# Contracting 64 rows without zero padding in three products of a fused Mamba and expert layer

### What does this kernel compute?

```python
DM = C_ // 4            # 64
DI = 2 * DM             # 128
xs = chunks             # (4 * B, L, DM)
xz = x @ W_in.T         # W_in: (2 * DI, DM), so 64 channels are contracted
xc, z = (xz[..., :DI], xz[..., DI:])
xc = silu(causal_conv4(xc) + b_conv)
...                     # dt, B, C, the scan over L, gate by silu(z), W_outp
yn = layernorm(ym, g_norm1, b_norm1)
yn = gelu(yn @ W_fc1.T + b_fc1) @ W_fc2.T + b_fc2    # W_fc1: (256, DM)
ym = yn + skip_scale * xs
...                     # W_out, batch norm, silu, residual, then the experts
```

### What was edited?

The weights of X, Z and F lose the padding: one copy of the 64 rows lies in each half of the partitions, and the matmul reads only the half that its chunk lies in. The four products F of a pair of chunks are issued so that the row half alternates from one to the next; the order of their banks and of ScalarE's reads follows, so that the bank alternates with it. The vector operations that fold the taps into the weights become half as wide.

```diff
-_fc1 = [("F", h, m) for h in range(2) for m in range(2)]
+_fc1 = [("F", h, m) for m in range(2) for h in range(2)]
...
-        wx_s, wz_s = sb("wx_s", [P, KC, 2, P]), sb("wz_s", [P, 2, P])
+        wx_s, wz_s = sb("wx_s", [P, KC, P]), sb("wz_s", [P, P])
...
-        wf1_s, wf2_s = sb("wf1_s", [P, 2, C]), sb("wf2_s", [P, 2, DM])
+        wf1_s, wf2_s = sb("wf1_s", [P, C]), sb("wf2_s", [P, 2, DM])
...
-                            for hh in range(2):
-                                for m in range(2):
-                                    to_act(c, ("F", hh, m), [(wf1_s[:, hh, m * P:m * P + P], yn[:])])
+                            for m in range(2):
+                                for hh in range(2):
+                                    at = slice(hh * DM, (hh + 1) * DM)
+                                    to_act(c, ("F", hh, m), [(wf1_s[at, m * P:m * P + P], yn[at, :])])
...
-                            to_act(c, "X", [(wx_s[:, k, cx % 2, :], xs[:, cx // 2, k:k + T]) for k in range(KC)])
-                            to_act(c, "Z", [(wz_s[:, cx % 2, :], xs_now[:, cx // 2, :])])
+                            at = slice(cx % 2 * DM, (cx % 2 + 1) * DM)
+                            to_act(c, "X", [(wx_s[at, k, :], xs[at, cx // 2, k:k + T]) for k in range(KC)])
+                            to_act(c, "Z", [(wz_s[at, :], xs_now[at, cx // 2, :])])
...
-                                for hh in range(2):
-                                    for m in range(2):
+                                for m in range(2):
+                                    for hh in range(2):
                                         f(gl[:, hh, m, :], full(c, ("F", hh, m)), ACT.Gelu, bias=col("b_fc1", m)).then_inc(sem["ga_evac"], 1)
...
-                link(stt(wx_s[:, k], wx_once, 0.5, taps_s[:, k, :].unsqueeze(1).to_broadcast([P, 2, P]), ALU.mult, ALU.mult))
+                link(stt(wx_s[:, k, :], wx_once, 0.5, taps_s[:, k, :], ALU.mult, ALU.mult))
```

More of the change, by code:

```diff
@@ L246, in build @@
         taps_s = hy[:, 0, :].rearrange("p (k d) -> p k d", k=KC)
-        wx_once = hy[:, 1, 0:2 * P].rearrange("p (h d) -> p h d", h=2)
+        wx_once = hy[:, 1, 0:P]
         yg = sb("yg_s", [P, 2, T])
@@ L1015 @@
         L0["A_log"].reshape(UNITS, JU, NS)[:, at_d, at_n].T], 1)
-    def at_half(w):
-        o = np.zeros((P, 2, w.shape[1]), w.dtype)
-        for k in range(2):
-            o[k * DM:(k + 1) * DM, k] = w
-        return o
     W_in, Wx = L0["W_in"], L0["W_xproj"]
@@ L1034 @@
         x=g["x"].reshape(B, KT, P, PER_IMAGE, T).transpose(0, 3, 2, 1, 4).reshape(TILES, P, KT, T),
-        small=small, wx=at_half(W_in[:DI].T), taps=np.broadcast_to(L0["W_conv"].reshape(DI, KC).T, (P, KC, DI)), wz=at_half(W_in[DI:].T), wdtl=Wx[:RK], wdtr=L0["W_dt"].T,
+        small=small, wx=np.concatenate([W_in[:DI].T] * 2), taps=np.broadcast_to(L0["W_conv"].reshape(DI, KC).T, (P, KC, DI)), wz=np.concatenate([W_in[DI:].T] * 2), wdtl=Wx[:RK], wdtr=L0["W_dt"].T,
         wb=Wx[RK:RK + NS].T[:, at_n], wc=Wx[RK + NS:].T[:, at_n], wo=L0["W_outp"].T,
-        wf1=at_half(L0["W_fc1"].T), wf2=L0["W_fc2"].T.reshape(2, P, DM).transpose(1, 0, 2), wout=wout, w1=experts(FF["w1"]), w2=experts(FF["w2"]),
+        wf1=np.concatenate([L0["W_fc1"].T] * 2), wf2=L0["W_fc2"].T.reshape(2, P, DM).transpose(1, 0, 2), wout=wout, w1=experts(FF["w1"]), w2=experts(FF["w2"]),
         b2=np.concatenate([FF["b2"]] * PARTS), router=FF["router_w"].T.reshape(KT, P, NE).transpose(1, 0, 2),
```

### What does the profiler show before the change?

One profiled execution on the slowest core, in us unless ns is written; L12 is line 12 of the kernel. 1 busy time (PEld: TensorE's weight loads), 2 busy tenths in 40 slices (PEclk: granted clock), 3 DMA queues, 4 the chain that ended last, 5 costly groups with the idle time before them and its releaser, 6 DMA issues.

```text
span 6688.1 us, 52487 instructions
## 1 busy us (share of the span) xinstructions
PE 5147.3 (77%) x13698; PEld 1811.4 (27%) x13698; DVE 5172.6 (77%) x5531; ACT 4179.1 (62%) x6801; POOL 3376.8 (50%) x2532
## 2 busy tenths in 40 slices
PE   4678777777777777877877777878777777787778
PEld 1122222222222222222222222222222222222223
DVE  5887788777877777887778788778877787877782
ACT  4666666666666666666665666666666666666664
POOL 3655455555555555555545555555555455554550
PEclk8788888888888888888888888888888888888899
DMA  6765666666666666666666666566666566666670
GB/s 182 221 183 177 178 189 186 183 181 179 183 182 187 182 176 178 187 186 183 179 179 187 179 188 181 175 179 187 188 185 178 173 190 181 189 181 175 182 199 21
DMA packets 365987, 1200.64 MB, mean 180 GB/s; under 512 B 69056, under 2 KB 70112, under 8 KB 365432
## 3 DMA queue, kind: packets, MB, share of 16 engines
q1 hardware_dynamic: 365688, 1197.29, 61.5%
HBM read 1113.13 MB, written 83.89 MB: 179 GB/s over the span
## 4 chain that ended last, share of the span: by engine, by line
PE 41%; DVE 23%; ACT 21%; issue 11%; DMA 2%; SPq 1%; POOL 0%; DVEq 0%; ACTq 0%; POOLq 0%
PE ga L396 30%; DVE pa L808 12%; PE gd L416 6%; DVE hy L777 4%; ACT L701 4%; ACT L714 3%; ACT pa L594 3%; ACT hc L589 3%; PE py L388 2%; ACT ge L707 2%; DMA dd<-spill 1%; DVE za L824 1%; DMA spill<-v 1%; DVE tn_s L862 1%; PE ga L473 1%
## 5 line engine op out<-in xcount | busy, mean ns | idle before, releaser
L956 POOL TENSOR_TENSOR dd<-dd,bs 128x512 f32<-128x512 f32 x2048 | 2728.1, 1342 | 2269.5 <-DMA dd<-spill 2144.8
L808 DVE TENSOR_TENSOR_SCAN pa<-pa,state,dd 128x512 f32<-128x512 f32 x2048 | 2584.7, 1279 | 596.8 <-ACT pa L594 581.9
L594 ACT ACTIVATE pa<-dd,small_s 128x512 f32<-128x512 f32 x2048 | 1387.0, 685 | 60.5 <-DMA dd<-spill 25.3
L777 DVE TENSOR_TENSOR hy<-pa,cs 128x1024 f32<-128x1024 f32 x1024 | 1246.5, 1217 | 18.7
L396 PE MATMUL ga<-tn_s,w_s 128*128 128x512 f32 x2048 | 1160.1, 700 | 37.3 <-ACT hc L572 17.9
L416 PE MATMUL gd<-hc,w_s 128*128 128x512 f32 x2048 | 1006.7, 624 | 24.6 <-DVE hc L814 24.6
L584 ACT ACTIVATE state<-pa 128x2 f32<-128x2 f32 x1024 | 169.7, 166 | 1111.8 <-DVE hy L777 1110.6
L388 PE MATMUL py<-hy,red_s 128*32 128x512 f32 x4096 | 604.2, 662 | 278.9 <-DVE hy L777 278.9
L396 PE MATMUL ga<-xs_s,wx_s 128*128 128x512 f32 x1024 | 613.9, 755 | 208.5 <-ACT gl L630 200.7
L396 PEld LDWEIGHTS ga<-tn_s,w_s 128*128 128x128 f32 x2048 | 418.3, 221 | 663.4 <-issue 518.9
L416 PEld LDWEIGHTS gd<-hc,w_s 128*128 128x128 f32 x2048 | 387.8, 199 | 634.3 <-issue 586.3
(11 more groups left out here) (131 smaller groups left out, 5861.8 us busy)
## 6 DMA issues: line engine op xcount, KB each, us to landing
dd<-spill SPq DMA_DIRECT2D x2048, 384.0 KB, 4.2
dd<-spill SPq DMA_DIRECT2D x2048, 128.0 KB, 4.7
spill<-v SPq DMA_DIRECT2D x128, 512.0 KB
xn_s<-in_x SPq DMA_DIRECT2D x32, 512.0 KB, 8.1
x_s<-in_x SPq DMA_DIRECT2D x32, 512.0 KB, 6.2
out_y<-fin_s SPq DMA_DIRECT2D x64, 256.0 KB, 4.2
w_s<-in_w SPq DMA_DIRECT2D x2, 2048.0 KB
hy<-in_taps SPq DMA_DIRECT2D x1, 256.0 KB
```

The lines of the kernel that those rows point to most:

```text
L594: f(pa[:, u % 4, :], dd[:, u % SLOTS, 0, :], ACT.Exp, scale=col("A", group(u)[2])).then_inc(sem["exp"], 1)
L777: tt(hy[:, at:at + 2, :], pa[:, 2 * j % 4:2 * j % 4 + 2, :], cs[:, c % 2, :].unsqueeze(1).to_broadcast([P, 2, T]), ALU.mult).then_inc(sem[ ...
L808: nc.vector.tensor_tensor_scan(pa[:, u % 4, :], pa[:, u % 4, :], dd[:, u % SLOTS, 1, :], state_at(n if i % PER_IMAGE else None), ALU.mult, ...
L956: tt(at, at, bs[:, c % 2, :], ALU.mult).then_inc(sem["bx"], 1)
```

### What were the times without the change?

| | before |
|---|---|
| median of three runs | 6681.98 us (6672.8 to 6692.47) |
| the profiled execution's own time | 6690.01 us |
| its span | 6688.1 us |
| TensorE matmuls busy | 5147.3 us (77%) |
| VectorE busy | 5172.6 us (77%) |
| ScalarE busy | 4179.1 us (62%) |
| GpSimd busy | 3376.8 us (50%) |
| mean granted TensorE clock | 0.879 of full |

### What was expected?

TensorE was taken as the largest part of the chain of waits, 41% of the span. Gains of some 11 us (F) and about 1 us (setup) cancel a 12 us loss: no change, 6681 us, range 6650 to 6712.

### Faster or slower?

Change in run time: +5.4%.

The changed kernel took 7039.25 us (median of 4 runs, 7023.87 to 7059.72), the kernel before beside it 6680.31 us. The ratio is 1.0537, with a 95% interval from 1.0503 to 1.0572: 359 us slower. The span of the profiled execution went from 6688.1 to 7022.0 us, and the mean granted TensorE clock from 0.879 to 0.824.

The account below looks back on a forecast made before the run.

Parts of the forecast that it names:

- 11 and 1 us gained and 12 us lost: Whole kernel: F's overlap saves some 11 us, setup about 1 us; changes between full and row-half products cost 12 us.
- the change removes zeros, not columns ... I expect their busy time to stay: X and Z on TensorE: every matmul still streams 512 columns, so busy time stays, X at 614 us.
- the 0.60 us a record: X on TensorE before the change: 614 us in 1024 records, taken as the time that stays.
- the slowest time that it considered: All form changes fall on the path, gelus gain nothing: 6712 us; chance 0.21 of slower by over 0.3%.
- X and Z can't run beside another: The five matmuls of one X and Z use the same row half, so none overlap; no gain there.
- Only F can gain: F's second pair overlaps on different row halves: last gelu 0.17 us earlier, twice a round, some 11 us over 32 rounds.
- Going over and back costs 0.15 us a block: Full to row-half and back, six blocks a round: 0.9 us, 30 us over 32 rounds, 12 us on the chain.

### Why was the prediction wrong?

The prediction was no change, 6681 us, with a range of 6650 to 6712 us. (Its terms, 11 and 1 us gained and 12 us lost, add up to 6682 us; nothing hangs on the 1 us.) Measured were 7039 us. A chunk is named below by the `c` of the program's block in which its X and Z are issued.

**The main cause, shown: the half-row X and Z did not bring TensorE's clock back after a wait.** In the kernel before, TensorE waits some 5 to 7 us ahead of X (in chunk 0 ahead of the norm's product right before X) in chunks 0 and 1 and enters X at a granted clock of 0.50 (1.2 GHz); within the zero-padded, full-row X the clock then rises to 1.00 (2.4 GHz). With 64 rows it stayed at 0.50, in a middle round of chunk 0 for 14.7 us of unbroken work: the norm's product, X, Z and the full products behind them. With X and Z of chunk 0 alone over 64 rows the kernel took 6824 us, 142 us more. With the same edit in chunk 2, where X follows other products at the full clock in every full round, it took 6696 us, 14 us more; there X took 3.5 us at the full clock, and 7.0 us in the two places where, while the pipeline fills, it stands behind a wait. With 96 rows in chunk 0 it took 6682 us, no more than before. X and Z of all four chunks together took 7002 us, 319 of the 359 us.

Chunks 1 and 3 were not run alone; if the parts add, they carry the 163 us that are left of the 319 (319 less 142 less 14). In chunk 3 the half-row X mostly begins at 0.50 right behind some 3.7 us of full products, and there the clock did rise within it in 16 of 28 blocks, at most 1.4 us after its start. Whether it is the 64 rows or the use of one row half that matters stays open, and so does the cause of the 40 us that came only with F over half rows as well.

**The step that failed: "the change removes zeros, not columns ... I expect their busy time to stay".** The busy time of X was to stay at 614 us; it became 753 us. The argument held at a given clock: entered at 1.00, X took 3.54 us instead of 3.44 us. But the 0.60 us a record was a mean over blocks at both levels of the clock, and the padded products had a second effect: the clock rose while they ran. The trace before showed both levels: X blocks of 3.4 us in chunk 2 and of 6.2 us in chunk 1, all of the same shape. The prediction took the clock as given, and none of its rivals had it as a price; the slowest time that it considered was 6712 us.

On this point the Trainium skill (TensorE: Matmul & The Clock Gate, Part 1: The HAM clock gate) gives the same two levels and says that activity releases the throttle. The levels agree with this trace. That being busy is enough does not hold here: with the 64-row X and Z, TensorE was busy for all of 14.71 us at 0.50. The measurement decides.

**"X and Z can't run beside another": held.** All five of their products take one row half, and they did not overlap.

**"Only F can gain": the mechanism held, its size was small and the gain was lost.** From the start of the first gelu to the end of the last it was 3.45 us before and 3.17 us after in chunk 2, 0.28 us saved where 0.17 us were forecast. But F alone over half rows left the kernel at 6687 us instead of 6682 us, which is not clear of noise. In 46 of its 64 blocks the second layer behind F ran partly at the lower clock, and in 19 of the 32 rounds the second pair of F in chunk 0 did too, so that its gelus took 4.1 us instead of 3.4 us; before, none did. What the overlap saved was spent again.

**"Going over and back costs 0.15 us a block": too small.** With X and Z of chunk 2 alone over 64 rows, at the full clock, it measured 0.40 us a round. It was forecast from a product with 24 rows. That would be 13 us in 32 rounds, and that kernel was 14 us slower; but its 29 full rounds took 5939.9 us in the profile against 5938.7 us before, so how much of the 0.40 us reaches the end is not shown. Here the size alone was off, and it is at most a small part of the loss.

### What carries over to other kernels?

Zero rows in a float32 matmul cost no time in this kernel at the full clock, and with them the clock came back within the product after a wait. Before contracting fewer rows, look up the granted clock at which each instance of the product starts: where TensorE has just waited, keep the full-row form, or first try one such place alone. And read a mean duration by instance: two levels of one shape in one trace say that something besides the shape sets the time.

### What did the runs show of the hardware?

- The clock fell without a long wait: with F alone over half rows, the reduction and the second layer behind F ran at 0.64 on the mean in one place (4.62 us). Within that F TensorE had waited only 0.88 us, and right behind it 0.29 us. In the kernel before, with a wait of 0.87 us within F, the same stretch took 3.04 us at 1.00.
- The lower clock outlasted the half-row products. Behind the half-row X and Z, the full-row diagonal product took 2.07 us instead of 1.02 us and the reduction 1.94 us instead of 1.06 us before the clock rose.
- At the full clock two F products on different row halves and banks ran side by side, 1.13 us for the pair instead of 1.88 us.
- With 96 rows in place of 64 in chunk 0, the clock rose within X as with 128, and the kernel took 6682 us.
